# A graph-network message pass: the window's store and load issued by the sync engine instead of ScalarE

## The chip, the cores and the metric

One core of one Trainium2 chip. The metric is the device time of the whole program in microseconds (us), of which the median of three runs is given. TensorE, VectorE, ScalarE and GpSimd compute; the sync engine only waits and issues transfers. In the profile they are PE (PEld for its weight loads), DVE, ACT, POOL and SP. A name with a q behind it (ACTq, SPq) is that engine's queue of instructions, where waits, register work and the issue of a transfer stand.

## The reference, cut to what matters

12,500 nodes with 128 features; 412,500 edges sorted by destination, each with 32 features. The program runs a message-passing layer, a norm, a two-stage graph convolution and a norm. The change touches the message pass alone:

```python
msg_in = jnp.concatenate([x[row], edge_attr], axis=-1)
h = msg_in @ W1 + b1
h = jax.nn.gelu(_layernorm(h, g1, be1), approximate=False)
msg = h @ W2 + b2
agg = jax.ops.segment_sum(msg, col, num_segments=x.shape[0])
```

The kernel computes the node's part of `h` once per node into a table in device memory, gathers a row of it per edge, adds the edge's part, normalises, takes the gelu, and sums the hidden rows per destination (`W2` is applied after the sum). In the same loop it writes a matrix of edge counts, which the convolution uses later.

## The kernel before, in words

**Tiling.** The edges are cut into 404 groups of 1024 (8 tiles of 128). A group's destinations fall into a window of 64 node rows of the array `acc` in device memory, 257 numbers each. Four buffers (a ring, index k = s mod 4) hold the gathered rows and hidden rows of the groups in work. A step s does the early work of group s and the late work of groups s-2 to s-4. All engines run the same steps, each in an order that is written out by hand, joined by semaphores. There is no planner: the order of the lines is the order of the work. Loops are unrolled by 4 steps on POOL, PE and DVE (`ring_steps`) and by 8 steps on SP and ACT (`double_ring_steps`, because the buffer of counts alternates between two halves).

**What each engine does in step s.** POOL issues 8 gathers of rows of the table (L545) for a group ahead. PE makes the edges' part (L562), sums hidden rows into a window in PSUM (`segment_sum`, L574, of groups s-4 and s-3), and between these makes 9 count products (L590; 6 in steps with k = 0) into two PSUM buffers that alternate. DVE joins the gathered rows with PE's part (L638), computes the variance (L644 to L656) and the inverse root, scales and shifts hidden rows (L701, L711), writes the marks that the count products read (L723, L736), and adds the PSUM window of group s-4 to the window in SBUF (`add`, L453). ACT scales the other hidden rows (`multiply`, L834), takes the gelu (L843), and copies each count product out of PSUM (`evict`, L854).

**The window.** `window_add` (L428) has two SBUF windows that alternate. `load(s)` waits until all stores up to group s-1 have landed (semaphore `win_out`), reads the group's first row number with `value_load`, and issues the transfer of 64 rows from `acc` into SBUF. `add(s)` waits for PE's sum and that load. `store(s)` waits for `add(s)`, reads the row number and issues the transfer back. The next load waits for this store since windows can overlap. `carry` increments a semaphore of the issuing engine.

**ACT's order in step s** (L858): two evictions, `multiply` if k is odd, three evictions, `store(s-4)`, four evictions, `multiply` if k is even, `load(s-3)`, four gelu instructions of group s-2. PE's order (L595) puts the count products 0 and 1, then half of the sum's last part (`segment_sum` chunk 2), count products 2 and 3, chunk 3 with which the sum of group s-4 is complete, and then the rest. Count product n needs the eviction of product n-2, as there are two PSUM buffers.

**SP's order in step s** (L514): wait for the variance of group s-4 (its ring buffer is then free), issue the three transfers of group s (`idx`, `ea_t`, `ea_n`; 260 KB). Every fourth step it then issues `keep_counts` (L508): it waits for the last eviction of the ring of four groups before and stores the finished half of the counts (2964.5 KB). ACT's first eviction into a half waits until that half's earlier store has landed (`counts_out`, L852).

**After the last step** ACT evicts the last counts, stores and loads the windows of the last four groups between the last `multiply` and gelu, and waits for the last store; SP issues the last `keep_counts` as soon as the last eviction is done. Then all engines meet at the end of the block.

## Time and profile before

| what | value |
|---|---|
| runs, median of 3 | 9807.92 us (9801.3 to 9819.2) |
| profiled execution, its own time | 9805.07 us |
| profiled execution, span | 9803.3 us |
| PE busy | 7510.0 us, 77% |
| DVE busy | 5688.4 us, 58% |
| POOL busy | 5499.4 us, 56% |
| ACT busy | 3402.2 us, 35% |
| mean granted TensorE clock | 0.892 |
| message pass (steps 0 to 403) | from about 228 us to 5784 us of the span |

The span is the time between the first and the last instruction; the execution's own time is 1.8 us longer, and the median of the runs 2.9 us longer than that. A share of busy time is a mean over stages that have different limits: in the message pass DVE is busy for more than eight tenths of each slice, in the convolution after it for one tenth.

### The profile page before, as it was taken

The page shows a single profiled execution, that of the slowest core. Times are in us where ns is not written, and L with a number is a line of the kernel's source. Part 1 is how long each engine was busy: PE and PEld are TensorE (multiplying, and loading weights), DVE is VectorE, ACT ScalarE, POOL GpSimd, SP SyncE. Part 2 cuts the span into 40 slices and gives each one's busy share as a digit, 9 for nine tenths or more (in the row PEclk, how much of TensorE's full clock was granted, in tenths as well). Part 3 has the DMA queues.
Part 4 walks back from the last instruction along what each step waited for, and adds up shares of the span by engine and source line. Part 5 has one row for each costly group of instructions (what it writes and reads, how often), then busy time and mean ns, then how long its engine had stood idle before and what let it go on. Part 6 is the DMA issues. An engine that isn't in the chain of part 4 may idle for free. (4 is left out here: it accounts for less than half of the span.)

```text
span 9803.3 us, 178473 instructions
## 1 busy us (share of the span) xinstructions
PE 7510.0 (77%) x42663; PEld 3458.9 (35%) x42663; DVE 5688.4 (58%) x15055; ACT 3402.2 (35%) x7109; POOL 5499.4 (56%) x5563
## 2 busy tenths in 40 slices
PE   4777777777777777777777774999999579999982
PEld 3222222222222222222222253444444244444441
DVE  5888888888888888888888866111111131111114
ACT  2555555555555555555555534000000020000002
POOL 0655555555555555555555521766666247666650
PEclk8888888888888888888888887999999789999995
DMA  5555555555555556555655554877777568777883
GB/s 196 182 185 178 184 179 181 181 181 182 178 185 177 186 175 187 175 188 175 187 175 188 175 166 162 256 249 247 245 244 244 135 215 257 250 248 248 252 218 100
DMA packets 1011073, 1939.60 MB, mean 198 GB/s; under 512 B 242422, under 2 KB 843759, under 8 KB 996592
## 3 DMA queue, kind: packets, MB, share of 16 engines
q1 hardware_dynamic: 621334, 1090.82, 33.0%
q0 software_dynamic: 266496, 757.95, 28.0%
q10 hardware_dynamic: 122560, 83.43, 2.9%
q8 instruction: 221, 3.62, 0.2%
q14 instruction: 462, 3.78, 0.1%
HBM read 1535.57 MB, written 396.02 MB: 197 GB/s over the span
## 5 line engine op out<-in xcount | busy, mean ns | idle before, releaser
L545 POOL DMA_INDIRECT msg_rows<-table,msg_idx x3232 | 3279.2, 1015 | 2216.7 <-DVE msg_hid L711 913.7
L1071 PE MATMUL conv_ps_dense<-conv_adj,split 128*128 128x484 bf16 x14112 | 3028.0, 374 | 180.4 <-DMA conv_adj<-counts 85.9
L1036 POOL DMA_INDIRECT conv_rows<-conv_table,conv_idx x2304 | 2201.7, 956 | 1569.9 <-issue 739.9
L590 PE MATMUL msg_ps_count<-msg_code_marks,msg_row_marks 128*128 128x363 bf16 x6666 | 1667.4, 365 | 1518.4 <-DVE msg_code_marks L736 1371.4
L854 ACT ACTIVATE msg_counts<-msg_ps_count 128x363 bf16<-128x363 f32 x3333 | 1596.8, 504 | 1900.3 <-PE msg_ps_count L590 1774.7
L574 PE MATMUL msg_ps_sum<-msg_hid,msg_onehot 128*64 128x257 f32 x6464 | 1976.9, 437 | 14.4 <-ACT msg_hid L843 14.4
L1071 PEld LDWEIGHTS conv_ps_dense<-conv_adj,split 128*128 128x128 bf16 x14112 | 1352.4, 97 | 1729.2 <-issue 179.1
L1094 DVE TENSOR_TENSOR cols<-cols,conv_ps_dense 128x11 f32 x2112 | 353.2, 167 | 1940.4 <-DVE cols L1094 1294.3
L590 PEld LDWEIGHTS msg_ps_count<-msg_code_marks,msg_row_marks 128*128 128x128 bf16 x6666 | 504.7, 106 | 2732.7 <-issue 1820.4
L1670 ACT ACTIVATE cols<-cols,colc 128x896 f32<-128x896 f32 x28 | 29.1, 1041 | 3551.4 <-DVE cols L1677 3551.2
L638 DVE TENSOR_TENSOR msg_rows<-msg_rows,msg_ps_e 128x576 f32<-128x576 f32 x1616 | 1204.7, 746 | 40.8 <-PE msg_ps_e L562 25.7
L574 PEld LDWEIGHTS msg_ps_sum<-msg_hid,msg_onehot 128*64 128x64 f32 x6464 | 856.3, 153 | 931.8 <-issue 663.0
L843 ACT ACTIVATE msg_hid<-msg_hid 128x512 f32<-128x512 f32 x1616 | 883.8, 618 | 282.2 <-DVE msg_hid L711 210.4
L736 DVE TENSOR_SCALAR msg_code_marks<-ramp,code 128x1089 bf16<-128x1089 f16 x2222 | 968.9, 506 | 8.6
L834 ACT ACTIVATE msg_hid<-msg_rows,msg_rstd 128x256 f32<-128x256 f32 x1616 | 682.8, 496 | 229.9 <-DVE msg_rstd L686 213.0
L701 DVE SCALAR_TENSOR_TENSOR msg_hid<-msg_rows,msg_rstd,msg_ps_const 128x256 f32<-128x256 f32 x1616 | 717.6, 476 | 7.1
L562 PE MATMUL msg_ps_e<-wm,msg_ea_t 32*128 32x288 f32 x6464 | 627.3, 455 | 55.9 <-DMA msg_ea_n<-in_ea_n 47.0
L453 DVE TENSOR_TENSOR msg_window<-msg_window,msg_ps_sum 64x257 f32<-64x257 f32 x404 | 170.3, 421 | 853.5 <-PE msg_ps_sum L574 838.1
L711 DVE TENSOR_TENSOR msg_hid<-msg_hid,msg_ps_const 128x512 f32<-128x512 f32 x808 | 539.7, 679 | 1.1 <-ACT msg_hid L834 0.4
L1094 DVE TENSOR_TENSOR cols<-cols,conv_ps_near 128x64 f32 x288 | 63.9, 222 | 778.7 <-PE conv_ps_near L1058 638.6
L562 PEld LDWEIGHTS msg_ps_e<-wm,msg_ea_t 32*128 32x128 f32 x6464 | 255.7, 184 | 312.0 <-issue 260.3
L723 DVE TENSOR_TENSOR msg_row_marks<-msg_ps_const,row_of 128x1536 bf16<-128x1536 f32 x202 | 326.8, 1618 | 0.0
(212 smaller groups left out, 3408.8 us busy)
## 6 DMA issues: line engine op xcount, KB each, us to landing
conv_adj<-counts SPq DMA_DIRECT2D x1344, 423.5 KB
counts<-msg_counts SPq DMA_DIRECT2D x101, 2964.5 KB, 9.7
msg_ea_t<-in_ea_t SPq DMA_DIRECT2D x404, 128.0 KB
msg_ea_n<-in_ea_n SPq DMA_DIRECT2D x404, 128.0 KB
msg_rows<-table,msg_idx POOLq DMA_INDIRECT x3232, 3.0
conv_rows<-conv_table,conv_idx POOLq DMA_INDIRECT x2304
msg_window<-acc ACTq DMA_DIRECT2D x404, 64.2 KB
acc<-msg_window ACTq DMA_DIRECT2D x404, 64.2 KB
```

The source lines that it names most:

```text
L545: nc.gpsimd.indirect_dma_start(rows[:, k, t, :], None, m["table"], bass.IndirectOffsetOnAxis(idx[:, k * TG + t:k * TG + t + 1], axis=0)).t ...
L562: last = nc.tensor.matmul(ps_e[:, c % 2, j, 0:TV], ea_t[r, k, t // QK, :], m["wm"][r, :], start=True, stop=True)
L574: ins = nc.tensor.matmul(ps_sum[k % 2], onehot[:, k, t, :], hid[:, k, t, :], start=(t == 0), stop=(t == TG - 1))
L590: ins = nc.tensor.matmul(ps_count[:, n % 2, 0:MW], row_marks[:, 2 * p + j, :], code_marks[:, p - PAIRS_OF[k][0], j, c * MW:(c + 1) * MW], ...
L638: nc.vector.tensor_tensor(r, r, ps_e[:, c % 2, :, 0:TV], ALU.add).then_inc(joined, 1)
L701: ins = nc.vector.scalar_tensor_tensor(out=hid[:, k, t, 0:H], in0=rows[:, k, t, 0:H], scalar=rstd[:, k % 2, t:t + 1], in1=be1, op0=ALU.mul ...
L736: nc.vector.tensor_scalar(code_marks[:, n, j, :], m["ramp"][:, :], m["code"][:, bass.ds(i * CT + (2 * p + j), 1)], None, ALU.is_equal).the ...
L834: ins = nc.scalar.activation(hid[:, k, t, 0:H], rows[:, k, t, 0:H], ACT.Identity, scale=rstd[:, k % 2, t:t + 1])
L843: nc.scalar.activation(h, h, ACT.Gelu).then_inc(activated, 1)
L854: nc.scalar.activation(counts[:, h, c * BANK_B:(c + 1) * BANK_B, p * SLOTS:(p + 1) * SLOTS], ps_count[:, n % 2, 0:MW].rearrange("p (b s) - ...
L1036: nc.gpsimd.indirect_dma_start(rows[:, r, t, :], None, m["conv_table"][layer], bass.IndirectOffsetOnAxis(idx[:, r * TG + t:r * TG + t + 1] ...
L1071: last = nc.tensor.matmul(ps_dense[k][:, 0:dense], m["split"][:, c * CH_B + b, q * D:(q + 1) * D], adj[:, n % A_RING, :, :, b * SW:(b + 1) ...
```

## The change

`store` and `load` of the window are issued by SP. Their waits, the reading of the row number and the transfers stay as they are. SP's step now begins with `store(s-4)`, then `load(s-3)`, then the three transfers of group s+4 (the wait of these is the same: the variance of group s), then `keep_counts` at k = 3. The transfers of the first four groups stand ahead of the loop, and the host pads the edge arrays by four groups of zeros, which are loaded and not used. `keep_counts` has the same arguments, but its step now comes after the variance of group s where it was after that of group s-4. After the loop SP does the last stores and loads and waits for them, and then issues the last `keep_counts`.

```diff
--- before.py
+++ after.py
@@ -432,19 +432,19 @@
     held = [both[h * WIN:(h + 1) * WIN, :] for h in range(2)]
     win_in, win_out, added = semaphores(nc, m, "win", ["in", "out", "added"])
 
-    def store(act, s, k):
-
-        act.wait_ge(added, s + 1)
-        carry(act, m["went"][1])
-        low = nc.scalar.value_load(m["low"][0:1, bass.ds(s, 1)], min_val=0, max_val=sh.NP)
-        act.dma_start(acc[bass.ds(low, WIN), :], held[k % 2]).then_inc(win_out, 16)
-
-    def load(act, s, k):
-
-        wait_for(act, win_out, s * 16)
-        carry(act, m["went"][1])
-        low = nc.scalar.value_load(m["low"][0:1, bass.ds(s, 1)], min_val=0, max_val=sh.NP)
-        act.dma_start(held[k % 2], acc[bass.ds(low, WIN), :]).then_inc(win_in, 16)
+    def store(sp, s, k):
+
+        sp.wait_ge(added, s + 1)
+        carry(sp, m["went"][2])
+        low = nc.sync.value_load(m["low"][0:1, bass.ds(s, 1)], min_val=0, max_val=sh.NP)
+        sp.dma_start(acc[bass.ds(low, WIN), :], held[k % 2]).then_inc(win_out, 16)
+
+    def load(sp, s, k):
+
+        wait_for(sp, win_out, s * 16)
+        carry(sp, m["went"][2])
+        low = nc.sync.value_load(m["low"][0:1, bass.ds(s, 1)], min_val=0, max_val=sh.NP)
+        sp.dma_start(held[k % 2], acc[bass.ds(low, WIN), :]).then_inc(win_in, 16)
 
     def add(dve, s, k):
 
@@ -452,8 +452,8 @@
         dve.wait_ge(win_in, s * 16 + 16)
         nc.vector.tensor_tensor(held[k % 2], held[k % 2], ps_sum[k % 2], ALU.add).then_inc(added, 1)
 
-    def stored(act):
-        act.wait_ge(win_out, 16 * sh.G)
+    def stored(sp):
+        sp.wait_ge(win_out, 16 * sh.G)
 
     return store, load, add, stored, added, [win_in, win_out, added]
 
@@ -511,7 +511,7 @@
                 sp.dma_start(m["counts"][h][bass.ds(at, 1), :, :].rearrange("o p w -> p (o w)"),
                              counts[:, h, 0:sh.NT, :].rearrange("p b w -> p (b w)")).then_inc(counts_out[h], 16)
 
-            def step(s, i, k, h, at):
+            def edges(s, k):
 
 
                 wait_for(sp, var_ok, s - (RING - 1))
@@ -522,11 +522,30 @@
                              ).then_inc(edges_in[k], 16)
                 sp.dma_start(ea_n[:, k, :, :], a["ea_n"][bass.ds(s * P, P), :].rearrange("p (t d) -> p t d", t=TG)
                              ).then_inc(edges_in[k], 16)
+
+            def step(s, i, k, h, at):
+                if not isinstance(s, int):
+                    store(sp, s - 4, k)
+                if not isinstance(s, int) or s >= 3:
+                    load(sp, s - 3, k + 1)
+                edges(s + RING, k)
                 if k == RING - 1 and not isinstance(s, int):
                     keep_counts(i, 1 - h, at if h else at - 1)
+            for k in range(RING):
+                edges(k, k)
             for h in range(2):
                 sp.sem_inc(counts_out[h], 16)
             double_ring_steps(sp, sh.G, step)
+            store(sp, sh.G - 4, 0)
+            load(sp, sh.G - 3, 1)
+            store(sp, sh.G - 3, 1)
+            load(sp, sh.G - 2, 2)
+            store(sp, sh.G - 2, 2)
+            load(sp, sh.G - 1, 3)
+            store(sp, sh.G - 1, 3)
+            stored(sp)
+            for k in range(RING):
+                sp.wait_ge(edges_in[k], 48 * (sh.G // RING + 1))
             keep_counts(sh.CN, 0, sh.CN // 2)
             for h in range(2):
                 sp.wait_ge(counts_out[h], 16 * ((sh.CN + 1 - h) // 2) + 16)
@@ -868,28 +887,16 @@
                 if k % 2 and (not isinstance(s, int) or s >= 2):
                     multiply(s - 2, (k - 2) % RING, pair)
                 evict_part(2, 5)
-                if not isinstance(s, int):
-                    store(act, s - 4, k)
                 evict_part(5, 9)
                 if k % 2 == 0 and (not isinstance(s, int) or s >= 2):
                     multiply(s - 2, (k - 2) % RING, pair)
-                if not isinstance(s, int) or s >= 3:
-                    load(act, s - 3, k + 1)
                 if not isinstance(s, int) or s >= 2:
                     gelu(s - 2, (k - 2) % RING)
             double_ring_steps(act, sh.G, step)
             evict(sh.CN - 1, RING - 1, 0, sh.CN // 2, 0, 9)
-            store(act, sh.G - 4, 0)
-            load(act, sh.G - 3, 1)
-            store(act, sh.G - 3, 1)
-            load(act, sh.G - 2, 2)
             for g in (sh.G - 2, sh.G - 1):
                 multiply(g, g % RING, sh.G // 2 - 1)
                 gelu(g, g % RING)
-            store(act, sh.G - 2, 2)
-            load(act, sh.G - 1, 3)
-            store(act, sh.G - 1, 3)
-            stored(act)
     return [*edges_in, *own, *win_sems]
 
 
@@ -1885,7 +1892,8 @@
     pad = sh.GC * GE - e
     src = np.concatenate([src, np.zeros(pad, src.dtype)])
     dst = np.concatenate([dst, np.full(pad, n, dst.dtype)])
-    ea = np.concatenate([edge_attr, np.zeros((pad, ED), edge_attr.dtype)])[0:g * GE]
+    ge = g + RING
+    ea = np.concatenate([edge_attr, np.zeros((ge * GE - e, ED), edge_attr.dtype)])
     xp = np.concatenate([x, np.zeros((nt * P - n, D), x.dtype)])
     c = np.ascontiguousarray
     by_group = src.reshape(sh.GC, TG, P)
@@ -1894,9 +1902,9 @@
         "in_src_cols": c(by_group[0:sh.DG].transpose(2, 0, 1)),
         "in_dst_rows": c(dst.reshape(sh.CP, RING * QG, PAIR)),
         "in_dst_cols": c(dst.reshape(sh.GC, TG, P).transpose(2, 0, 1)),
-        "in_ea_n": c(ea.reshape(g, TG, P, ED).transpose(0, 2, 1, 3).reshape(g * P, TG * ED)),
-
-        "in_ea_t": c(ea.reshape(g, TG // QK, QK, P, ED).transpose(0, 2, 4, 1, 3).reshape(g * P, TG // QK * P)),
+        "in_ea_n": c(ea.reshape(ge, TG, P, ED).transpose(0, 2, 1, 3).reshape(ge * P, TG * ED)),
+
+        "in_ea_t": c(ea.reshape(ge, TG // QK, QK, P, ED).transpose(0, 2, 4, 1, 3).reshape(ge * P, TG // QK * P)),
         "in_xt": c(xp.T),
         "in_x_rows": c(xp.reshape(nt, P, D).transpose(1, 0, 2)),
     }
```

## Rows read from the trace of the kernel before

**Rows 1.** The page's groups: line engine op, count | busy, mean ns | idle before, releaser

```profile
L453 DVE TENSOR_TENSOR msg_window<-msg_window,msg_ps_sum 64x257 f32<-64x257 f32 x404 | 170.3, 421 | 853.5 <-PE msg_ps_sum L574 838.1
```

**Rows 2.** Waits, 500:5800: engine line <- releaser: us in total, times, longest us

```profile
PE msg_ps_count L590 <- DVE msg_code_marks L736: 1308.4, 385, 6.0
PE msg_ps_count L590 <- ACT msg_counts L854: 137.7, 239, 1.7
```

**Rows 3.** Busy time of the engines over eight steps, with count of instructions

```profile
3018.33:3127.17 108.84, 78.92 (x388) 31.91 (x388) 90.60 (x225) 61.79 (x132) 64.87 (x64) 0.87 0.58 181
```

**Rows 4.** Line L446, 2000:4000: min/median/max ns, first and last start

```profile
L446 ACTq TENSOR_LOAD <-low x147: 273/282/967, 2000.9 to 3994.0; - x147
```

**Rows 5.** Timeline, an even step: start us, duration us, instruction [idle before <-releaser]

```profile
3039.83 0.51 ACTq L447 DMA_DIRECT2D msg_window<-acc  x1
...
3040.45 2.19 ACT L843 ACTIVATE msg_hid<-msg_hid 128x512 f32<-128x512 f32 x4 [1.02 <-DVE msg_hid L711]
...
3042.55 0.86 ACT L854 ACTIVATE msg_counts<-msg_ps_count 128x363 bf16<-128x363 f32 x2
3043.09 0.11 PEld L590 LDWEIGHTS msg_ps_count<-msg_code_marks,msg_row_marks 128*128 128x128 bf16 x2 [0.64 <-ACT msg_counts L854]
...
3044.89 0.12 PEld L590 LDWEIGHTS msg_ps_count<-msg_code_marks,msg_row_marks 128*128 128x128 bf16 x2 [0.39 <-ACT msg_counts L854]
```

**Rows 6.** Timeline, the other three even steps of the same eight

```profile
3069.79 0.12 PEld L590 LDWEIGHTS msg_ps_count<-msg_code_marks,msg_row_marks 128*128 128x128 bf16 x2 [0.72 <-ACT msg_counts L854]
...
3097.10 0.12 PEld L590 LDWEIGHTS msg_ps_count<-msg_code_marks,msg_row_marks 128*128 128x128 bf16 x2 [0.95 <-ACT msg_counts L854]
...
3124.58 0.89 ACT L854 ACTIVATE msg_counts<-msg_ps_count 128x363 bf16<-128x363 f32 x2 [0.93 <-issue]
3125.14 0.11 PEld L590 LDWEIGHTS msg_ps_count<-msg_code_marks,msg_row_marks 128*128 128x128 bf16 x2 [1.68 <-ACT msg_counts L854]
```

**Rows 7.** Timeline, an odd step

```profile
3059.07 1.11 ACT L854 ACTIVATE msg_counts<-msg_ps_count 128x363 bf16<-128x363 f32 x2 [0.55 <-PE msg_ps_count L590]
```

**Rows 8.** Timeline, from SP's step with k = 3 on

```profile
3068.07 0.42 SPq L523 DMA_DIRECT2D msg_ea_n<-in_ea_n  x1
...
3068.84 0.95 POOL L545 DMA_INDIRECT msg_rows<-table,msg_idx  x1 [0.30 <-issue]
...
3071.82 0.41 DVE L453 TENSOR_TENSOR msg_window<-msg_window,msg_ps_sum 64x257 f32<-64x257 f32 x1 [1.84 <-PE msg_ps_sum L574]
...
3082.57 1.12 ACT L854 ACTIVATE msg_counts<-msg_ps_count 128x363 bf16<-128x363 f32 x2 [1.73 <-PE msg_ps_count L590]
...
3084.23 0.75 DVE L638 TENSOR_TENSOR msg_rows<-msg_rows,msg_ps_e 128x576 f32<-128x576 f32 x1
...
3088.05 0.43 DVE L453 TENSOR_TENSOR msg_window<-msg_window,msg_ps_sum 64x257 f32<-64x257 f32 x1 [2.67 <-PE msg_ps_sum L574]
```

**Rows 9.** The counts' transfer (L511, 2000:4000)

```profile
DMA to landing us min/median/max: 9.7/9.7/9.8
```

**Rows 10.** DMA queues, 3023:3030: packets, MB, share of 16 engines; then issues

```profile
q1 hardware_dynamic: 112, 2.66, 102.0%
...
msg_rows<-table,msg_idx POOLq DMA_INDIRECT x4
```

**Rows 11.** DMA queues, 500:5800: packets, MB, share of 16 engines

```profile
q0 software_dynamic: 147024, 502.04, 34.2%
```

**Rows 12.** Timeline, the end of the message pass

```profile
5748.54 0.35 SPq L511 DMA_DIRECT2D counts<-msg_counts  x1
...
5752.57 0.51 ACTq L440 DMA_DIRECT2D acc<-msg_window  x1
5758.57 0.52 ACTq L447 DMA_DIRECT2D msg_window<-acc  x1
5760.78 0.43 DVE L453 TENSOR_TENSOR msg_window<-msg_window,msg_ps_sum 64x257 f32<-64x257 f32 x1 [9.60 <-DMA msg_window<-acc]
...
5784.22 1.84 DVE L1225 TENSOR_SCALAR place<-place 128x3232 f32<-128x3232 f32 x1 [3.22 <-PEq L463]
```

## The prediction, made before the change was run

> **What bounds the kernel now.** The chain that ended last says nothing of this change, since it shows only the last norm. So I read the page's groups first, then the waits, then the timeline of eight steps. The page shows that DVE, the busiest engine of the message pass, has one large wait: 853.5 us ahead of the 404 window adds, 838.1 of them for PE's sum (L574) [rows 1]. Eight steps last 108.84 us and hold 90.60 us of DVE's work [rows 3]; 404 steps are 50.5 such periods, about 5500 us. DVE's work and the wait at each add are the message pass, so whatever makes PE's sum earlier shortens it, and whatever only frees ACT does not.
>
> PE in turn waits mostly for DVE's marks (1308.4 us) and for ACT's evictions only 137.7 us, 239 times [rows 2]. The second number is the ceiling of what a freer ACT can give through PE.
>
> The odd and the even steps differ. In an odd step PE starts late since the marks of rows and codes come last in DVE's even step; ACT is then idle and waits for PE (0.55 us ahead of its second pair of evictions) [rows 7]. Nothing that leaves ACT helps there. In an even step ACT comes late: its gelu starts 1.02 us after its last eviction ended, at 3040.45, and the `load` issued at 3039.83 (0.51 us, with 0.28 us of reading the row number ahead of it) lies in this gap [rows 4, 5]. The gelu lasts 2.19 us, the first eviction of the next step starts at its end (3042.55), and PE's third count product waits for that eviction. Behind it stand count product 3, chunk 3 of the sum, and DVE's add.
>
> **The change part by part.**
>
> *The load leaves ACT, even steps (the gain).* A weight load of PE that follows the sum without an external delay still shows 0.39 us of wait, as at 3044.89 [rows 5]; this is the ordinary gap. The late ones show 0.64, 0.72, 0.95 and 1.68 us in the four even steps of a period [rows 5, 6]. Over 0.39 this is 0.25, 0.33, 0.56 and 1.29 us. ACT is relieved by the gap that the load leaves: 1.02 us less a remainder that I put at 0.07, so 0.95 us. That covers the first three whole; the fourth, in which ACT's loop of eight steps turns round and its eviction had another 0.93 us of idle time with nothing to wait for [rows 6], gets 0.95. Sum: 0.25 + 0.33 + 0.56 + 0.95 = 2.09 us a period. Times 50 periods (the first steps have no windows): 105 us. Bounds: nothing, if ACT's gelu was held by DVE's shift (L711, the releaser in the row) and not by the load; 137.7 us if every wait of PE for ACT goes. I take 105, nearer to the upper end, because the load's issue ends 0.11 us before the gelu starts, and the four gelus need the last shift only for their fourth.
>
> The whole gain passes on. DVE waits at these adds for PE's sum, and so does the work behind the add: place, joins, marks, the next odd step's PE work. What is late next is PE's own chain (two count products, four sum products), and that is no shorter.
>
> *The store leaves ACT.* It stands after DVE's add, where PE's remaining count products have a buffer ready; I cost it at nothing between 0 and the rest of the 137.7 us, and the cover is ACT's idle time before its evictions. The odd steps' load gives nothing for the same reason.
>
> *SP takes both.* SP did twelve issues in four steps and waited for the rest. It issues the store after the add, and the load after the store's landing, both before the variance of the same step, which is what its next transfers wait for. So these are not later, except behind the counts (below). They are needed four steps on, some 50 us.
>
> *The same queue as the counts.* This is the dangerous part. Every fourth step SP issues 2964.5 KB, which take 9.7 us to land [rows 9], and now the window's store stands behind them. `keep_counts` also moves three steps later: before, it waited for the last eviction of a ring; now it follows the edge transfers of step k = 3, of which the last was issued at 3068.07 for 0.42 us [rows 8]. So the counts are issued at about 3068.7. The edge transfers ahead of them still have 0.26 MB to move; at the counts' own rate (2964.5 KB in 9.7 us) that is 0.9 us, so they land at about 3079.3. Then:
> - the add at 3071.82 releases a store that lands at about 3080.5, a load issued at 3081.2 that lands at about 3083; the next add is at 3088.05 [rows 8]: 5 us spare;
> - ACT's next eviction into that half of the buffer is at 3082.57 [rows 8]: 3.3 us spare, before at least four steps;
> - gathers issued from 3068.84 on wait out the burst. The one of 3068.84 is the fourth of its group, joined at 3084.23 [rows 8]. In the before trace a burst holds back the other queues: in 3023:3030 the counts' queue has 102% of the engines while four gathers are issued, and no gather packet moves [rows 10]. Released at 3079.3, the first lands within 1 us: 4 us spare. A gather takes 34.2% of 5300 us over 3062 gathers, 0.59 us of all engines [rows 11], so the five behind it land by 3083.
> None of these is late, so I cost the queue at 0. Lower bound 0, since no step waits on them now; the upper bound is the slower rival.
>
> The Trainium skill ("DMA: Bandwidth & Descriptors", section "Queues, rings and completion order") says that an engine takes turns between queues but works off one ring in order. By the first half, the window on ACT's queue would have passed the counts, and the change would lose that. The trace shows otherwise: a store issued at 5752.57, 4 us into a burst, delayed the load that waits for it until 5758.57, when the burst ended [rows 12]. So the loss of the own queue changes the sum by 0 by this row, and by up to 9 us of cover, not of path, by the page.
>
> *The end.* Before, the last counts were issued at 5748.54, beside the last windows [rows 12]. Now they come after the last store has landed, just ahead of 5784.22, and the block ends only when they have landed: +9.7 us. In return the last windows gain: the add at 5760.78 waited 9.60 us for a load that the burst held back; now that burst starts some 4.6 us earlier, and the windows leave ACT's multiply and gelu free. I take 2.7 us of gain (between 0 and 4.6). Net +7.
>
> **The sum.** On the profiled execution, 9805.07 - 105 + 7 = 9707. The median of the runs is 2.9 us above it: 9710. Range of this case alone 9675 to 9750 (the 137.7 us at one end, the fourth step's share of 48 us left out at the other).
>
> **The rivals.**
> - *B, more than the load.* ACT's loop body loses its window instructions, and the unexplained 0.93 us at the turn [rows 6] shrinks with it. Then the fourth step gives 1.29 instead of 0.95, and other waits on ACT go too: at most -137.7 + 7, so 9677 on the runs' scale. Against it: the turn itself stays. The Trainium skill ("Runtime: NRT & Kernel Launch", "Instruction fetch mechanics") says that a taken branch whose target is outside the fetched window stalls; the loop still branches, and whether the shorter body fits is not to be seen in the trace.
> - *C, the relief does not reach PE.* The gelu starts when DVE's shift ends, as the row's releaser says, and half or more of the gain is gone: 0 to 52 us of gain, 9763 to 9815, centre 9790. Against it: DVE's shift before that gelu ended ahead of the load's issue.
> - *D, slower.* The burst now meets gathers that are queued, which in [rows 10] it did not. If the gathers take equal turns, the five of 3 us in all push the landing from 3079.3 to 3082.3: still in time. It decides at 3083: from there each us is a us of ACT's eviction, of the join and soon of the add, once in four steps, 101 times. A burst stretched to end at 3085 costs 2 x 101 = 202 us: 9912. For it: edge transfers and window now share the ring; against it: the landing times are 9.7 to 9.8 in all cases of the window [rows 9].
>
> **How the numbers follow.** Forecast 0.63, B 0.12, C 0.14, D 0.11. The predicted time is the forecast's, 9710. A measurement of this kernel can tell about 0.2% (20 us) from no change. Faster by more: forecast, B and 0.05 of C, 0.80. Within: 0.09, from C. Slower: D, 0.11. The range goes from 9660 (B and 17 us below it) to 9815 (the whole of C), which leaves out D and a little at the ends.
>
> **What would show it.** Right: in even steps the gelu follows the eviction by 0.1 us, PE's waits for ACT fall from 137.7 us to under 40, the waits at L453 fall by about 105 us, the eight steps last 106.8 us, odd steps keep their waits at the add (2.67 us at 3088.05), and the message pass ends with a burst of 9.7 us. Wrong: waits of DVE for a window or a gather, of ACT for the counts' landing (D), the same wait at L453 with an earlier gelu (C), or no stall at ACT's turn (B).

## The result: 9575 us, 233 us less where 98 were forecast

The median after is 9575.01 us (three runs, 9572.14 to 9575.25) against 9807.92. The ratio is 0.976, with a 95% interval of 0.9738 to 0.9782. The forecast of 9710 was wrong: the direction was right, the gain is 2.4 times as large, and the time lies below the range (9660 to 9815). The profiled span is 9573.2 us (before 9803.3), the mean granted TensorE clock 0.894 (before 0.892).

Three lines of the profile's page after: the window adds, the queue by which instructions are fetched, and the counts' issues.

```profile
L453 DVE TENSOR_TENSOR msg_window<-msg_window,msg_ps_sum 64x257 f32<-64x257 f32 x404 | 170.3, 422 | 646.0 <-PE msg_ps_sum L593 632.5
...
q14 instruction: 216, 1.77, 0.1%
...
counts<-msg_counts SPq DMA_DIRECT2D x101, 2964.5 KB, 11.0
```

DVE's wait ahead of the adds fell by 207.5 us, from the 853.5 of [rows 1]: the gain is where the prediction looked for it. The line of the instruction queue read "q14 instruction: 462, 3.78, 0.1%" on the page of before; the prediction makes no use of it.

The waits of after, 500:5560, in the columns of [rows 2]:

```profile
PE msg_ps_count L609 <- DVE msg_code_marks L755: 1313.9, 384, 6.1
DVE msg_window L453 <- PE msg_ps_sum L593: 604.7, 385, 4.3
DVE msg_window L453 <- DMA msg_window<-acc: 13.5, 2, 7.7
PE msg_ps_count L609 <- ACT msg_counts L873: 0.3, 1, 0.3
```

PE's 137.7 us of waits for ACT [rows 2] are 0.3 us. DVE waits for a window twice, both times behind the last step (7.70 and 5.79 us; before, twice as well, 9.60 and 5.79), so the sync engine's queue is not late in the loop. Eight steps after, in the columns of [rows 3] (stretch, length, busy time of PE, PEld, DVE, ACT and POOL, clock, DMA share, GB/s):

```profile
2958.98:3063.65 104.67, 77.27 (x398) 31.95 (x396) 91.29 (x227) 61.19 (x131) 65.79 (x65) 0.89 0.62 191
```

DVE does the same work in 104.67 us instead of 108.84. What ACT does in an even step now, to be read beside [rows 5]:

```profile
3031.67 0.50 ACT L873 ACTIVATE msg_counts<-msg_ps_count 128x363 bf16<-128x363 f32 x1 [0.92 <-PE msg_ps_count L609]
...
3032.07 2.17 ACT L862 ACTIVATE msg_hid<-msg_hid 128x512 f32<-128x512 f32 x4
...
3034.36 0.89 ACT L873 ACTIVATE msg_counts<-msg_ps_count 128x363 bf16<-128x363 f32 x2
...
3035.57 0.43 PEld L609 LDWEIGHTS msg_ps_count<-msg_code_marks,msg_row_marks 128*128 128x128 bf16 x4 [0.39 <-ACT msg_counts L873]
```

The gelu follows its eviction at once, and PE's weight loads show the ordinary 0.39 us. The first count product of this step was made at 3033.84 and its eviction began at 3034.36; with the load's 1.02 us ahead of the gelu it would have begun some 0.9 us later.

**Where the gain lies, step by step.** I took the mean length of each of the eight steps of ACT's and DVE's double loop over 46 periods (steps 24 to 391), from a step's first join of gathered rows (L638 before, L657 after) to the next one's, and in brackets DVE's idle time ahead of the window add:

```
step mod 8     0            1            2            3            4            5            6            7        sum
before    14.78 [1.77] 13.11 [2.71] 14.23 [1.13] 12.25 [2.69] 16.53 [2.99] 12.41 [2.01] 13.91 [0.83] 12.02 [2.45] 109.24
after     14.45 [1.44] 12.55 [2.16] 13.60 [0.51] 11.74 [2.17] 14.45 [1.44] 12.54 [2.14] 13.64 [0.51] 11.70 [2.14] 104.67
```

The difference is 4.57 us per period, 228 us over 50. The even steps give 0.33, 0.63, 2.08 and 0.27 (3.31 in all), the odd ones 0.56, 0.51, -0.13 and 0.32 (1.26). In step 4 ACT's loop turns round (the last row of [rows 6]). The forecast had 0.33, 0.56, 0.95 and 0.25, and nothing for the odd steps. So two things had to be explained: 1.13 us at the turn, and 1.26 us in the odd steps, in which ACT waits for PE.

### The profile page after: what moved, and what is told of

Same layout as the page of the kernel before. It is cut to its first block and busy times, and to the rows that moved or that the text cites. A ratio compares the mean times of both kernels' runs of the same rounds, so it can differ in the third digit from the quotient of the medians.

```text
span 9573.2 us, 178640 instructions
## 1 busy us (share of the span) xinstructions
PE 7411.4 (77%) x42663; PEld 3453.5 (36%) x42663; DVE 5685.6 (59%) x15055; ACT 3368.3 (35%) x7108; POOL 5496.8 (57%) x5563
## 5 line engine op out<-in xcount | busy, mean ns | idle before, releaser
L609 PE MATMUL msg_ps_count<-msg_code_marks,msg_row_marks 128*128 128x363 bf16 x6666 | 1621.3, 359 | 1383.1 <-DVE msg_code_marks L755 1378.6
L593 PE MATMUL msg_ps_sum<-msg_hid,msg_onehot 128*64 128x257 f32 x6464 | 1946.7, 431 | 10.7 <-ACT msg_hid L862 10.7
L657 DVE TENSOR_TENSOR msg_rows<-msg_rows,msg_ps_e 128x576 f32<-128x576 f32 x1616 | 1201.0, 743 | 19.9 <-DMA msg_rows<-table,msg_idx 14.9
L453 DVE TENSOR_TENSOR msg_window<-msg_window,msg_ps_sum 64x257 f32<-64x257 f32 x404 | 170.3, 422 | 646.0 <-PE msg_ps_sum L593 632.5
## 6 DMA issues: line engine op xcount, KB each, us to landing
counts<-msg_counts SPq DMA_DIRECT2D x101, 2964.5 KB, 11.0
```

Source lines behind the costliest of these rows:

```text
L593: ins = nc.tensor.matmul(ps_sum[k % 2], onehot[:, k, t, :], hid[:, k, t, :], start=(t == 0), stop=(t == TG - 1))
L609: ins = nc.tensor.matmul(ps_count[:, n % 2, 0:MW], row_marks[:, 2 * p + j, :], code_marks[:, p - PAIRS_OF[k][0], j, c * MW:(c + 1) * MW], ...
L657: nc.vector.tensor_tensor(r, r, ps_e[:, c % 2, :, 0:TV], ALU.add).then_inc(joined, 1)
```

## The experiments

Groups 1 to 5 ask which part of the change works where; groups 6 and 7 ask about the odd steps. Ratios are to the kernel before, with 95% intervals.

**1. Is it the work or the length of ACT's program?** After, with 16 semaphore increments in each ACT step at the store's place (the e1 kernel) or with 4 (the e4 kernel). They compute nothing.

```diff
                 evict_part(2, 5)
+                if not isinstance(s, int):
+                    for _ in range(16):        # e4: 4
+                        carry(act, m["went"][1])
                 evict_part(5, 9)
```

> The changed kernel, with 16 increments of a semaphore that nobody waits on added to each of ACT's steps, at the place where the store stood (between its fifth and sixth eviction). ACT's loop of eight steps is then about as long as before the change (372 recorded instructions; 374 before, 244 after), with none of the window's waits or transfers. Theory F (fetching): what the sum missed is the refetching of ACT's instructions; the records of the instruction queue fall from 230 in the message pass to none. Then they are back here (about 4 or 5 in eight steps) and the time is 9650 to 9700 us. Theory W (work only): only what stands ahead of the gelu counts; at the store's place ACT has an idle us, so the time stays at 9575, within 20 us.

> As the first, with 4 increments for 16: 276 recorded instructions in ACT's loop, 0.3 us of ACT's time where it idles. Theory W: 9575, within 10 us. Theory F: 9575 too if 276 instructions still stay without refetching; with records in the instruction queue, 9620 or more. It tells the length from which the fetches return, and is the control for the third run, which has the same length.

Measured: 9623.83 us (0.9822, 0.9806 to 0.9839) and 9625.51 us (0.9822, 0.9806 to 0.9839). Sixteen increments cost no more than four: 49 and 50 us over after. That is more than work alone would cost (within 20 us of 9575) and less than the 9650 to 9700 expected with fetches. The instruction queue shows where it comes from. DMA queues over 500:5500 (packets, MB, share), first of before, then of the e1 kernel, then of the e4 kernel:

```profile
q14 instruction: 230, 1.88, 0.1%
```

```profile
q14 instruction: 237, 1.94, 0.1%
```

```profile
q14 instruction: 236, 1.93, 0.1%
```

After has no such line in this stretch. In 46 periods before fetched 230 blocks of 8 KB: five in every pass of ACT's loop of eight steps, three of them around its turn (at 3122.93, 3125.21 and 3127.69) and two inside it (3052.46 and 3093.68). After fetches none in the loop. The trace records 374 instructions of ACT per period before, 244 after, 372 in the e1 kernel and 276 in the e4 kernel. ACT's waits over 500:5560 show what the fetches cost in the e1 kernel:

```profile
ACT msg_counts L873 <- PE msg_ps_count L609: 1749.5, 1859, 2.4
ACT msg_counts L873 <- issue: 212.5, 87, 4.4
```

"Issue" is idle time with nothing to wait for. After has no such row; before had two over 500:5800:

```profile
ACT msg_counts L854 <- issue: 88.2, 67, 2.0
ACT msg_hid L843 <- issue: 66.8, 49, 2.9
```

A part of the first was the 0.93 us of [rows 6] that the prediction called unexplained. The second is one gelu in every period, the one ahead of step 2 of the table:

```profile
3094.47 2.19 ACT L843 ACTIVATE msg_hid<-msg_hid 128x512 f32<-128x512 f32 x4 [1.33 <-issue]
```

It starts 1.33 us late in all 46 periods, where the gelus ahead of steps 0, 4 and 6 have the load's 1.02 to 1.03, and a block of the instruction queue always moves 0.3 to 0.8 us ahead of it (here at 3093.68). So about 0.3 us of what step 2 gained belongs to a fetch and not to the load. Step 4 lasts 15.36 us in the e1 kernel and 15.39 in the e4 kernel, against 14.45 after and 16.53 before. So its 2.08 us are 1.17 us up to the e1 kernel and 0.91 us of fetching from there. The split is not quite that of before: in the e1 kernel the fetches of the turn meet the counts' transfer (group 4 below), before they did not, so the fetches of before may have cost less than 0.91 and the relief was then more than 1.17. No run has the load ahead of the gelu and no fetch, so the two are not priced apart at the turn.

**2. Does length count without fetches?** Two small instructions of ACT ahead of each gelu (each turns 128x288 numbers into a buffer that nothing reads).

```diff
+                if not isinstance(s, int):
+                    act.wait_ge(spared, s)
+                    nc.scalar.activation(spare[:, 0, :], m["ramp"][:, 0:288], ACT.Identity)
+                    nc.scalar.activation(spare[:, 1, :], m["ramp"][:, 0:288], ACT.Identity).then_inc(spared, 1)
                 if not isinstance(s, int) or s >= 2:
                     gelu(s - 2, (k - 2) % RING)
```

> The changed kernel with two extra ACT instructions of 128x288 (about 0.85 us together, on constants, read by nobody) in each step ahead of the gelu, where the load stood. No transfer, no window wait; the loop grows to about 276 recorded instructions. Theory W: ACT's work in this place costs what the load's did in the three even steps without a turn, 0.25 to 0.56 us each: four times about 0.3 us, 50 times, 60 us: 9625 to 9650 us. Theory F: without refetching it costs little, since the eviction waits for the count product anyway: 9575 to 9600 us.

Measured: 9568.44 us (0.9767, 0.975 to 0.9783), the time of after. ACT in an even step of this kernel:

```profile
2973.94 0.51 ACT L876 ACTIVATE msg_counts<-msg_ps_count 128x363 bf16<-128x363 f32 x1 [0.92 <-PE msg_ps_count L611]
2974.34 0.42 ACT L898 ACTIVATE msg_spare<-ramp 128x288 bf16<-128x288 f16 x1
2974.66 0.43 ACT L899 ACTIVATE msg_spare<-ramp 128x288 bf16<-128x288 f16 x1
2974.99 2.18 ACT L864 ACTIVATE msg_hid<-msg_hid 128x512 f32<-128x512 f32 x4
```

The gelu begins 0.65 us later than it would, and the even steps are as long as after (14.45, 13.61, 14.45 and 13.62): at least that much slack is left in an even step. The kernel has 267 recorded instructions of ACT per period, and no fetch; the e4 kernel has 276 and fetches. The Trainium skill ("Runtime: NRT & Kernel Launch", section "Instruction fetch mechanics") says that a taken branch whose target is outside the fetched window stalls until it is fetched; the three blocks around each turn of the longer loops (of 276 recorded instructions and more), and their absence in the shorter ones, agree with it.

**3. How much delay ahead of the gelu is free?** 16 and 24 increments there.

```diff
+                if not isinstance(s, int):
+                    for _ in range(16):        # e9: 24
+                        carry(act, m["went"][1])
                 if not isinstance(s, int) or s >= 2:
                     gelu(s - 2, (k - 2) % RING)
```

> The same 16 increments as in the first run, but ahead of the gelu, where the load stood. The length of ACT's loop (372 recorded instructions) and the fetches are those of the first run (9624 us); only the place differs: 1.08 us of ACT's time now lie between the eviction and the gelu, as the load's 1.02 did. If the prediction's term for the even steps is right (0.25, 0.33, 0.56 and 0.95 us in eight steps, 105 us), the time is 9710 to 9750 us, and the even steps are as long as before the change (14.8, 14.2, 16.5 and 13.9 us). If the place costs nothing, 9624. If the odd steps then also have the 2.7 us ahead of the add that they had before, they follow the even ones by TensorE's clock, and the time is near the 9800 of before.

> As the fifth run, with 24 increments for 16 ahead of the gelu. The 16 delayed the gelu by 0.67 us only (they start while the eviction still runs), where the load delayed it by 1.02 us, and in the trace of the changed kernel PE's count product needs the eviction about 0.65 us after it is ready. Theory (a slack of 0.65 us): 24 increments delay the gelu by 1.2 us and PE by 0.55 us in each even step, so the even steps grow by about 0.5 us each, 100 us in all: 9700 to 9760 us. Rival: the place has cover that the profile doesn't show; then the time stays at 9628, and the load's effect in the kernel before was not its time.

Measured: 9627.86 us (0.9827, 0.981 to 0.9843) and 9806.57 us (0.9999, 0.999 to 1.0009). Sixteen cost the same at either place; the 9710 us and more that the prediction's terms would have given did not come. With eight more the time is that of before, to 1.4 us, and above the 9700 to 9760 expected. The even step with 16:

```profile
2980.85 2.19 ACT L862 ACTIVATE msg_hid<-msg_hid 128x512 f32<-128x512 f32 x4 [0.67 <-DVE msg_hid L730]
...
2983.51 0.11 PEld L609 LDWEIGHTS msg_ps_count<-msg_code_marks,msg_row_marks 128*128 128x128 bf16 x2 [0.39 <-ACT msg_counts L873]
```

and with 24:

```profile
3039.22 2.19 ACT L862 ACTIVATE msg_hid<-msg_hid 128x512 f32<-128x512 f32 x4 [1.22 <-DVE msg_hid L730]
...
3041.86 0.11 PEld L609 LDWEIGHTS msg_ps_count<-msg_code_marks,msg_row_marks 128*128 128x128 bf16 x2 [0.84 <-ACT msg_counts L873]
```

A delay of 0.67 us leaves PE's weight load at 0.39; a delay of 1.22 gives 0.84. [Rows 5] had 1.02 and 0.64. The releaser in the brackets is DVE's shift in both, though only the increments differ, so the releaser named there is no proof of what held the gelu: the profile shows no name for work of the engine's own queue. Over all periods a delay of the gelu costs the even step behind it the delay less some 0.7 us: with 24 increments (1.21) steps 0, 2 and 6 are 0.51 to 0.53 us longer than after; before, a delay of 1.03 cost step 0 0.33 us, one of 1.33 cost step 2 0.63, and one of 1.02 cost step 6 0.27. Between the two kernels here the even steps lengthen by 2.4 us per period and the odd steps by 1.0, although in an odd step ACT waits for PE in both. Not all of the 2.4 is delay: 0.86 of it lies in step 4, and with 24 increments ACT fetches six blocks per pass instead of five. That the time comes out as that of before is partly chance.

**4. One half of the change alone.** The load back on ACT, the store on SP (the e2 kernel); and the store on ACT, the load on SP (the e6 kernel). The bodies of `load` or `store` are those of before, at their places of before, after the last step too.

```diff
-                if not isinstance(s, int) or s >= 3:
-                    load(sp, s - 3, k + 1)        # e6: store(sp, s - 4, k)
...
+                if not isinstance(s, int) or s >= 3:
+                    load(act, s - 3, k + 1)       # e6: store(act, s - 4, k)
```

> The changed kernel with the load back on ACT, ahead of the gelu, the store still on SP. ACT's loop has about 309 recorded instructions. Theory W: the prediction's term is this load alone, so its 105 us come back and no more: 9670 to 9690 us, no instruction fetches. Theory F: if a loop of this length is refetched, the waits at the turn come on top: 9730 to 9780 us, with records in the instruction queue. Odd steps keep the waits at the add of the changed kernel (2.15 us) by W; if they grow to 2.7 us again, the odd steps hang on the even ones through TensorE's clock.

> The changed kernel with the store back on ACT (between its fifth and sixth eviction), the load on SP. ACT's loop has about 308 recorded instructions, so it is fetched again. Theory: the store's place is covered, so the time is that of the first run, 9615 to 9640 us. If the store's own work in ACT's queue costs something beyond the fetches, 9650 or more. If a load on SP that waits for a store of the other queue is late behind the counts, DVE waits for the window, which it does not in the changed kernel.

Measured: 9988.62 us (1.0201, 1.0184 to 1.0218) and 9691.91 us (0.9891, 0.9874 to 0.9907). Both lose more than the part that they put back. The first is slower than before and above every case expected (9780 at the most); for the second the case "9650 or more" came. At the turn of its loop, when SP has just issued the counts:

```profile
3219.51 0.65 SPq L511 DMA_DIRECT2D counts<-msg_counts  x1
...
3226.55 0.89 ACT L868 ACTIVATE msg_counts<-msg_ps_count 128x363 bf16<-128x363 f32 x2 [4.62 <-issue]
3227.11 0.48 PE L604 MATMUL msg_ps_count<-msg_code_marks,msg_row_marks 128*128 128x363 bf16 x2 [3.63 <-ACT msg_counts L868]
...
3228.78 0.76 DVE L652 TENSOR_TENSOR msg_rows<-msg_rows,msg_ps_e 128x576 f32<-128x576 f32 x1 [3.96 <-PE msg_ps_e L576]
```

Both kernels fetch at the turn (316 and 309 recorded instructions per period). Before, the fetches of the turn that ended the eight steps of [rows 3] lay between 3122.9 and 3127.7, and the counts were issued after them, at 3130.19. With the window's transfers on SP the counts are issued at the turn itself, and ACT's program has to come past 2964.5 KB: the block that ends this wait moves at 3225.09, 5.6 us into the burst. Here ACT stands still for 4.62 us, PE after it 3.63, DVE 3.96; step 4 lasts 20.03 us instead of 16.53. The e6 kernel has it too, as this row of its waits over 500:5560 shows:

```profile
ACT msg_counts L867 <- issue: 414.9, 141, 6.1
```

The Trainium skill ("DMA: Bandwidth & Descriptors", section "Queues, rings and completion order") has each DMA engine take turns between the queues. The trace agrees so far that the block moved before the burst ended (it landed at 3231.77); that ACT stood still for 4.62 us speaks against short turns, though the trace does not say when the block was asked for.

The e2 kernel has a second loss, once a period as well: the load on ACT waits for a store that SP issued into the burst (counts at 3048.52), and the gelu behind it waits too.

```profile
3053.71 0.50 SPq L440 DMA_DIRECT2D acc<-msg_window  x1
...
3062.21 0.48 ACTq L447 DMA_DIRECT2D msg_window<-acc  x1
3062.81 2.19 ACT L857 ACTIVATE msg_hid<-msg_hid 128x512 f32<-128x512 f32 x4 [4.95 <-issue]
```

Step 1 of the table, which follows it, lasts 14.00 us instead of the 12.55 of after.

So these two runs cannot price the load and the store apart: the fetch is in both, it costs more than before, and the counts' burst adds its own wait. The prices have to come from groups 1 to 3.

**5. The end.** The last `keep_counts` after the store of group 400 and the load of 401, instead of after the last window.

```diff
             store(sp, sh.G - 4, 0)
             load(sp, sh.G - 3, 1)
+            keep_counts(sh.CN, 0, sh.CN // 2)
             store(sp, sh.G - 3, 1)
...
-            keep_counts(sh.CN, 0, sh.CN // 2)
```

> The changed kernel with the last store of the counts issued after the store of group 400 and the load of group 401, not after the last window. The prediction costs the late one at 9.7 us. If the burst then still ends ahead of the last windows, the time falls by 5 to 9 us (9566 to 9570), with the last windows a few us later where they meet the burst; if it only moves the wait to the windows, no change.

Measured: 9565.89 us (0.9762, 0.9746 to 0.9778); beside after, the difference of the medians (9 us) is too small for these intervals to tell apart, but the timeline shows it. After:

```profile
5524.05 0.42 DVE L453 TENSOR_TENSOR msg_window<-msg_window,msg_ps_sum 64x257 f32<-64x257 f32 x1 [4.26 <-PE msg_ps_sum L593]
...
5550.87 0.50 SPq L440 DMA_DIRECT2D acc<-msg_window  x1
5552.93 0.36 SPq L511 DMA_DIRECT2D counts<-msg_counts  x1
...
5561.90 1.84 DVE L1232 TENSOR_SCALAR place<-place 128x3232 f32<-128x3232 f32 x1 [11.84 <-PEq L463]
```

The e7 kernel:

```profile
5521.37 0.41 DVE L453 TENSOR_TENSOR msg_window<-msg_window,msg_ps_sum 64x257 f32<-64x257 f32 x1 [4.26 <-PE msg_ps_sum L593]
...
5527.79 0.50 SPq L511 DMA_DIRECT2D counts<-msg_counts  x1
5548.44 0.50 SPq L440 DMA_DIRECT2D acc<-msg_window  x1
...
5550.86 1.84 DVE L1232 TENSOR_SCALAR place<-place 128x3232 f32<-128x3232 f32 x1 [3.23 <-PEq L463]
```

From the add of group 400 to the next block the time is 37.85 us after and 29.49 in the e7 kernel. Before it was 33.45, from that add to the 5784.22 of [rows 12]:

```profile
5750.77 0.42 DVE L453 TENSOR_TENSOR msg_window<-msg_window,msg_ps_sum 64x257 f32<-64x257 f32 x1 [6.70 <-PE msg_ps_sum L574]
```

**6. What do the odd steps gain?** In an odd step PE stands idle for 4.7 to 6 us, until the marks are there, and then 18 matmul instructions (count products and the sum) run up to DVE's add. How long they take depends on the granted clock. Two odd steps of before, from PE's first count product to the add (columns as in [rows 3]; the third value from the end is the clock):

```profile
3055.01:3061.03 6.02, 6.02 (x18) 2.31 (x18) 3.64 (x9) 3.61 (x8) 4.80 (x5) 0.58 0.43 119
3081.75:3088.05 6.30, 6.30 (x18) 2.46 (x18) 3.63 (x9) 3.60 (x8) 4.85 (x5) 0.55 0.83 276
```

and two of after:

```profile
2968.91:2974.01 5.10, 5.10 (x18) 2.08 (x18) 3.63 (x9) 3.47 (x8) 3.92 (x4) 0.71 0.64 175
3020.70:3027.08 6.38, 6.38 (x18) 2.46 (x18) 3.62 (x8) 3.60 (x8) 4.86 (x5) 0.54 0.61 173
```

The same 18 take 5.10 us at a mean clock of 0.71 and 6.38 at 0.54. PE had been idle ahead of all four; in each the clock is first 0.5 of full speed (1.2 GHz) and rises to 2.4 GHz on the way, earlier in one than in the other. Over the 184 odd steps of the 46 periods the mean is 6.10 us at a clock of 0.574 before, and 5.78 at 0.615 after: 0.32 us a step, which is the gain of the odd steps. To take this away, PE repeats in odd steps the products of the edges' part (chunks 0 and 1) six times, with the same data and result, so that it isn't idle. Once on after (the e8 kernel) and once on before (the e10 kernel).

```diff
-                    for j in range(CHUNK):
+                    for j in [*range(CHUNK)] * again:
...
-                edge_part(s, i, k, (0, 1))
+                edge_part(s, i, k, (0, 1), 6 if k % 2 and not isinstance(s, int) else 1)
```

> The changed kernel with the first half of PE's edge part repeated six times in the odd steps (same data, same place in PSUM, signalled after the last), which fills 4 of the 4.7 to 6 us in which PE waits there for DVE's marks. Theory: PE's chain to the add takes 4.45 us in odd steps and 2.97 in even ones because the granted clock is at its lower level after that wait; with PE busy there it stays up, DVE's wait ahead of the odd adds falls from 2.15 to about 0.6 us, and the time falls by up to 4 x 1.5 us in eight steps, 300 us: 9280 to 9450 us. Rival: the clock does not follow this work, or the extra products delay the joins and the marks: 9575 or more.

> The kernel before with PE's repeated products in the odd steps, as in the eighth run (9147 us with the change). It asks what the change is worth when TensorE's clock does not fall. Of the 4.57 us that the change took off eight steps, 3.31 lie in even steps and 1.26 in odd ones. If the odd part was the clock's, it is gone here, and the change is worth 3.3 x 50 = 165 us: 9310 us. If the odd part was a cause of its own, 9375 us. If the load's and the fetches' effects needed the lowered clock, under 9250 us.

Measured: 9147.07 us (0.9338, 0.9322 to 0.9353) and 9366.28 us (0.9551, 0.9535 to 0.9567). More work on PE makes both kernels over 400 us faster. Eight steps and one odd step's stretch of the e8 kernel, and the adds on its page:

```profile
2707.95:2804.20 96.25, 86.79 (x550) 44.02 (x548) 90.57 (x225) 59.60 (x130) 65.41 (x64) 1.00 0.66 205
2717.92:2721.61 3.69, 3.69 (x18) 1.66 (x18) 3.63 (x8) 3.17 (x8) 2.98 (x3) 1.00 0.53 132
...
L453 DVE TENSOR_TENSOR msg_window<-msg_window,msg_ps_sum 64x257 f32<-64x257 f32 x404 | 170.3, 422 | 254.5 <-PE msg_ps_sum L593 231.3
```

The 18 take 3.69 us at the full clock. Between these two kernels the change is worth 219 us still. That is near the 9375 us expected if the odd steps had a cause of their own, not the 9310 expected if it was the clock; the steps show why. The even ones now give 3.57 us per period (0.32, 0.64, 2.29 and 0.32) instead of 3.31, and of the odd ones only step 1 differs, by 0.67 (11.32 against 10.65). In that step low stretches of the clock are left: the 18 instructions take 4.56 us at a mean clock of 0.82 in the e10 kernel and 3.93 at 0.95 in the e8 kernel. In steps 3 and 7 the clock is 1.00 in both, and in step 5 0.95 and 0.94; these three gain nothing. So the relief of the even steps stands by itself, and the odd steps gain only where the clock is low.

**7. How far can it be taken?** Six repeats with the e7 order (the e11 kernel), and nine (the e12 kernel).

> The changed kernel with both edits that gained: the repeated products (9147 us) and the last counts stored earlier (9 us less). They touch different stretches, so 9138 us, the fastest kernel so far.

> The same with nine repetitions for six. The wait for the marks is 4.7 to 6 us long, and six repetitions of the eight products fill about 4.6 us. If more work keeps the clock up for longer, DVE's wait ahead of the odd adds (0.05 to 0.3 us) has little left to give: 9120 to 9140 us. If the edge part now ends after the marks, it delays PE's count products in the odd steps by up to 1.5 us: 9200 to 9400 us.

Measured: 9144.46 us (0.9322, 0.9307 to 0.9338), 6.8% below before and 4.5% below after, but not to be told from the 9147.07 of the e8 kernel, so the 9 us of the new order at the end are not confirmed here; and 9551.82 us (0.9736, 0.972 to 0.9753). That is far above the 9400 expected at worst. With nine repeats the edges' part ends after the marks are written: PE no longer waits for them in the odd steps, its clock is 1.00 in all of them, and DVE waits for PE's sum again, 585.1 us ahead of L453 against 229.5 in the e11 kernel.

## Why the prediction was wrong

**What bounds the kernel: right.** The 838.1 us of [rows 1] became 632.5; the even steps were late through ACT.

**The even steps' terms: right in size for three.** 0.25, 0.33 and 0.56 us were measured as 0.27, 0.33 and 0.63. The reading behind them held: 0.39 us is PE's ordinary gap, and a gelu that starts earlier passes on what stands above it. But of the third, which the prediction put down to the load alone, about 0.3 us was a fetch (group 1).

**The fourth term failed: 0.95, measured 2.08.** This is one of the two large mistakes, 1.13 us per period or 57 us. It has two parts. The relief was at least 1.17 (0.22 more than put down). And up to 0.91 us were fetches of ACT's own program at the turn, which ended when the loop became short enough. No run separates the two parts closer than that. The prediction saw their mark, the "0.93 <-issue" of [rows 6], wrote it down as unexplained, and capped the term below it. Rival B named the mechanism and got 0.12; it allowed it 0.34 us, since it was held under the 137.7.

**"The ceiling" failed.** 137.7 us of [rows 2] is PE's idle time with ACT as the releaser. It went to 0.3, as forecast "under 40"; but the even steps alone gave 3.31 x 50 = 166 us. The row does not hold the other 28; that they passed through the evictions later in the turn's step is likely, but no run separates it. A row of waits of one pair of engines is no bound for what passes through other waits.

**"Nothing that leaves ACT helps there" failed: 1.26 us per period, 63 us.** The prediction put the odd steps at nothing. It is true of ACT's own instructions in the odd steps. But the same 18 matmul instructions took 5.1 us or 6.4 by where the clock rose. Before it rose at nearly one place in each odd step (4.83 to 4.97 us from the first join to the add in step 1, 4.84 to 4.97 in step 3, mean 4.66 over the four steps); after, that time is spread over 3.6 to 5.0 with a mean of 4.35, which is the whole 1.26. The fourth term and the odd steps together are 57 + 63 = 120 of the 135 us missed; the three small terms (0.09 a period, 4.5 us) and the tail (2.6) bring it to 127, and the other 8 lie outside the 46 periods that I compared or between the profiled executions and the medians.

**The store's place at nothing: right for its delay.** Sixteen increments there cost no more than four, and as much as ahead of the gelu (9623.83, 9625.51, 9627.86). It was wrong for its length: the store's instructions were part of what made the loop too long.

**The queue of the counts: right.** They land 10.9 us after their issue at the least and 12.8 at the most, where 10.6 were worked out from [rows 9]. The burst does hold the window back, and nobody waits. After, SP's own instructions around a burst:

```profile
2956.41 0.37 SPq L511 DMA_DIRECT2D counts<-msg_counts  x1
...
2960.84 0.54 SPq L440 DMA_DIRECT2D acc<-msg_window  x1
2969.29 0.52 SPq L447 DMA_DIRECT2D msg_window<-acc  x1
```

The load can be issued only 8.45 us after the store. It is needed at the add of 2974.01, 4.7 us after its issue; a load at the end of the message pass was used 2.2 us after its issue, so about 2.5 us are spare here, where the prediction had 5. Rival D did not come, but its mechanism is real where something short waits behind the burst: in group 4 it was ACT's program and ACT's load, and they made the e2 kernel slower than before.

**The end: right in kind.** +7 us forecast, +4.4 measured (33.45 to 37.85).

**A slip in the sum.** The upper end of the range of this case alone, with the fourth step's 48 us left out, is 9758 us and not 9750. Nothing hangs on it.

Of its signs, the gelu at 0.1 us behind the eviction and PE's waits under 40 us came true; the eight steps last 104.67 us and not 106.8, the wait at L453 fell by 207.5 and not by 105, and the odd steps did not keep theirs (2.71 to 2.16 in step 1). "No stall at ACT's turn", which was to prove it wrong, is what the trace shows. Not settled is how a shorter even step shifts the clock's rise in the odd one. The e9 kernel, with ACT's delays back and the window still on SP, has the odd steps of before (49.65 us per period against 49.78), so the link runs through ACT's timing in the even steps and not through the sync engine; more the runs don't say.

## What to carry to other kernels

Read the line of the instruction queue and the "issue" waits at the turn of a loop before an edit is costed: a removal from a loop's body can be worth a step that has nothing to do with what was removed, and here 32 recorded instructions more in a loop of 244 cost 50 us. A row of waits between two engines bounds what comes back through that pair and nothing else. And where an engine waits at every step for the same thing and then has to hurry, look at the granted clock of that stretch; filling the gap with repeated products was worth nearly twice the change itself.

## What the runs showed of the hardware

- ACT's loop of 244 or 267 recorded instructions was not fetched again in 46 passes; loops of 276 to 374 fetched five blocks of 8 KB in each pass, three of them at the turn, and one of 436 six. In the e1 and e4 kernels (372 and 276) the step of the turn was 0.9 us longer.
- Such a block, fetched while a burst of 2964.5 KB ran on another queue, held ACT for 4.62 us (e2 kernel), and up to 6.1 us (e6 kernel, the longest of 141 waits).
- Sixteen increments on ACT's queue delayed its next instruction by 0.67 us and 24 by 1.22: 0.07 us each for the last eight, while part of the first sixteen runs beside the instruction before.
- The granted clock was at 1.2 GHz when PE went on in the odd steps behind an idle gap of 4.7 to 6 us. With the gap filled the mean over the program rose from 0.894 to 0.956, and the time fell by 428 us.
